# Output norm of an attention stage: the variance's addition and the product with the inverse root on GpSimd instead of VectorE

**Trace summary.** How to read it: one execution, slowest core, us unless ns; L and a number is a source line. 1 busy time by engine, 2 the same in 40 slices (tenths; PEclk the granted TensorE clock), 3 DMA queues, 4 the chain that set the end, 5 groups by cost and what they waited for, 6 DMA issues and landing times. The chain is left out here.

```text
span 498.6 us, 12246 instructions
## 1 busy us (share of the span) xinstructions
PE 453.1 (91%) x3935; PEld 317.5 (64%) x3935; DVE 419.2 (84%) x1151; ACT 298.6 (60%) x627; POOL 158.1 (32%) x205
## 2 busy tenths in 40 slices
PE   0799899999999798999999999986988999999996
PEld 0455555666666576779888888863645666666664
DVE  3678999999999964799999999964589999999996
ACT  3655555555556476687878777644745555555553
POOL 2258599800000244345546464534320000000000
PEclk9999999999999989999999999966999999999999
DMA  6000410000000000000000000000000000000002
GB/s 217 32 7 27 140 38 2 0 0 0 0 0 1 1 1 1 1 1 2 0 0 0 0 0 0 1 1 1 1 3 1 1 0 0 0 0 0 0 0 84
DMA packets 6703, 7.06 MB, mean 14 GB/s; under 512 B 818, under 2 KB 5170, under 8 KB 6676
## 3 DMA queue, kind: packets, MB, share of 16 engines
q1 hardware_dynamic: 6532, 6.33, 4.0%
q10 hardware_dynamic: 144, 0.39, 0.2%
HBM read 5.67 MB, written 1.05 MB: 13 GB/s over the span
## 5 line engine op out<-in xcount | busy, mean ns | idle before, releaser
L330 ACT ACTIVATE h_hi<-h 128x512 f16<-128x512 f32 x144 | 90.7, 630 | 132.7 <-DVE h L851 132.7
L851 DVE SCALAR_TENSOR_TENSOR h<-bank,gate_s 128x512 f32<-128x512 f32 x144 | 99.4, 690 | 32.1 <-ACT gate_s L325 27.5
L1226 PE MATMUL bank<-w_hi,h_hi 128*128 (+1 forms) x576 | 105.1, 219 | 13.3 <-DVE h_lo L857 6.7
L1240 PE MATMUL bank<-xt_hi,w_hi 128*128 128x512 f16 x288 | 111.8, 388 | 5.2 <-DVE xt_lo L773 4.2
L1241 PE MATMUL bank<-xt_hi,w_lo 128*128 128x512 f16 x288 | 111.7, 388 | 0.0
L1242 PE MATMUL bank<-xt_lo,w_hi 128*128 128x512 f16 x288 | 111.7, 388 | 0.0
L1226 PE MATMUL bank<-w_hi,h_lo 128*128 (+1 forms) x576 | 104.4, 219 | 0.0
L1226 PE MATMUL bank<-w_lo,h_hi 128*128 (+1 forms) x576 | 104.3, 219 | 0.0
L857 DVE TENSOR_TENSOR h_lo<-h,h_hi 128x512 f16<-128x512 f32 x128 | 92.5, 723 | 0.1
L840 DVE SCALAR_TENSOR_TENSOR x<-bank,wts,x 128x128 f32<-128x128 f32 x288 | 86.4, 342 | 2.0 <-POOL wts L573 1.4
L325 ACT ACTIVATE gate_s<-bank 128x512 f32<-128x512 f32 x144 | 83.6, 581 | 0.0
(11 more groups left out here) (166 smaller groups left out, 828.7 us busy)
## 6 DMA issues: line engine op xcount, KB each, us to landing
wf<-in_w_ffn SPq DMA_DIRECT2D x8, 384.0 KB, 3.4
x<-in_x SPq DMA_DIRECT2D x4, 256.0 KB, 4.7
out_dram<-x SPq DMA_DIRECT2D x4, 256.0 KB, 2.3
cst<-in_consts SPq DMA_DIRECT2D x1, 455.0 KB, 5.0
wf<-in_w_ffn ACTq DMA_DIRECT2D x1, 384.0 KB, 3.9
wqkvg<-in_w_qkvg SPq DMA_DIRECT2D x1, 256.0 KB
wslots<-in_w_slots SPq DMA_DIRECT2D x3, 64.0 KB
wo<-in_w_out SPq DMA_DIRECT2D x1, 64.0 KB
```

The lines of the kernel that those rows point to most:

```text
L330: act.activation(h_hi[:, g, ih, :], h32[:, ih, :], ACT.Copy).then_inc(hhi_done, 1)
L851: nc.vector.scalar_tensor_tensor(h32[:, ih, :], up_ps[ih][:, :], HS / (XS * WS), gate_s[:, ih, :], ALU.mult, ALU.mult).then_inc(hmul_done, 1)
L1226: i = mm(dst, hp[:, g, ih, c * P:(c + 1) * P], wcols(wp, e, at, D), start=(k == 0), stop=(k == 3 * IH - 1))
L1240: mm(ps[:, :], wcols(w_hi, e, at, P), xt_hi[:, ts], start=True, stop=False)
```

**Starting point.**

| | before |
|---|---|
| median of 3 runs (lowest to highest) | 497.86 us (497.74 to 500.94) |
| span of the profiled execution | 498.6 us |
| busy, whole span: PE / DVE / ACT / POOL | 453.1 / 419.2 / 298.6 / 158.1 us |
| busy, 245 to 265 us (attention loop): PE / DVE / ACT / POOL | 19.18 / 18.96 / 16.48 / 10.56 of 20 us |
| granted PE clock, 245 to 265 us | 1.00 |
| busy, 325 to 345 us (end of attention): PE / DVE / ACT / POOL | 14.12 / 11.61 / 7.88 / 8.07 of 20 us |
| granted PE clock, 325 to 345 us | 0.66 |

**Computes.**

```python
o = jnp.einsum('bhts,bhsd->bhtd', A, v)
o = o.transpose(0, 2, 1, 3)
g = (x @ Wg).reshape(B, T, H, Dv)
on = o * jax.lax.rsqrt(jnp.mean(o * o, axis=-1, keepdims=True) + EPS) * gnorm_w
o = on * g * jax.nn.sigmoid(g)
return o.reshape(B, T, H * Dv) @ Wo
```

**Patch.** ScalarE's square takes the factor 32 ** -0.5, so that its sum is the mean. The addition of epsilon goes from VectorE to GpSimd, as an addition of a constant tile, and so does the product of the gated output with the inverse root, which no longer needs a factor. In GpSimd's loop both stand at `root_o`, ahead of `qk_low`.

```diff
@@ scalar: o_square
-                act.activation(o_sq[:, :], o1[:, :], ACT.Square).then_inc(S["sq_done"], 1)
+                act.activation(o_sq[:, :], o1[:, :], ACT.Square, scale=DK ** -0.5).then_inc(S["sq_done"], 1)
@@ gpsimd
+            nc.gpsimd.memset(eps[:, :], EPS)
...
             def root_o(c, p, n):
 
+                pool.wait_ge(S["ss_done"], c + 1)
+                if n >= 1:
+                    pool.wait_ge(S["orstd_done"], c)
+                nc.gpsimd.tensor_tensor(o_var[:, :], o_ss[:, :], eps[:, :], ALU.add).then_inc(S["o_var_done"], 1)
                 pool.wait_ge(S["o_var_done"], c + 1)
                 if n >= 1:
                     pool.wait_ge(S["o3_done"], c)
                 nc.gpsimd.tensor_tensor(o_rstd[:, :], o_var[:, :], power[:, 0:H], ALU.pow).then_inc(S["orstd_done"], 1)
+
+            def apply_o(c, p, n):
+
+                pool.wait_ge(S["orstd_done"], c + 1)
+                pool.wait_ge(S["o2_done"], c + 1)
+                if n >= 1:
+                    pool.wait_ge(S["o_turned"], c)
+                nc.gpsimd.tensor_tensor(o3[:, :].rearrange("p (h d) -> p h d", h=H), o2[:, :].rearrange("p (h d) -> p h d", h=H),
+                                        o_rstd[:, :].unsqueeze(2).broadcast_to([P, H, DK]), ALU.mult).then_inc(S["o3_done"], 1)
@@ gpsimd: attn_step, and the same twice behind the loop
                 if end:
                     root_o(*end)
+                    apply_o(*end)
                 if front:
                     qk_low(*front)
@@ vector
             def norm_squares(c, p, n):
 
                 dve.wait_ge(S["sq_done"], c + 1)
+                if n >= 1:
+                    dve.wait_ge(S["o_var_done"], c)
                 nc.vector.reduce_sum(o_ss[:, :], o_sq[:, :].rearrange("p (h d) -> p h d", h=H), AX_X).then_inc(S["ss_done"], 1)
-
-            def norm_variance(c, p, n):
-
-                dve.wait_ge(S["ss_done"], c + 1)
-                if n >= 1:
-                    dve.wait_ge(S["orstd_done"], c)
-                nc.vector.tensor_scalar(o_var[:, :], o_ss[:, :], DK * EPS, None, ALU.add).then_inc(S["o_var_done"], 1)
-
-            def norm_apply(c, p, n):
-
-                dve.wait_ge(S["orstd_done"], c + 1)
-                dve.wait_ge(S["o2_done"], c + 1)
-                if n >= 1:
-                    dve.wait_ge(S["o_turned"], c)
-                nc.vector.scalar_tensor_tensor(o3[:, :].rearrange("p (h d) -> p h d", h=H), o2[:, :].rearrange("p (h d) -> p h d", h=H),
-                                               DK ** 0.5, o_rstd[:, :].unsqueeze(2).broadcast_to([P, H, DK]), ALU.mult,
-                                               ALU.mult).then_inc(S["o3_done"], 1)
@@ vector: attn_step, and the same twice behind the loop
                 if last:
                     prob_scale(*last)
-                if end:
-                    norm_variance(*end)
                 if front:
                     clip_slots(*front)
                 if last:
                     prob_invert(*last)
                 if mid:
                     sums_product(*mid)
-                if end:
-                    norm_apply(*end)
                 if mid:
                     sums_inverse(*mid)
```

More of the change, by code:

```diff
@@ L184, in macaron_kernel @@
         power = sb("power", [P, NC])
+        eps = sb("eps", [P, H])
         o2 = sb("o2", [P, D])
@@ L712, in _ @@
             root_o(*out14)
+            apply_o(*out14)
             tokens(2, 1, 2)
@@ L715, in _ @@
             root_o(*out15)
+            apply_o(*out15)
             tokens(2, 2, NG)
@@ L1131, in _ @@
             prob_scale(*fifteen)
-            norm_variance(*out14)
             prob_invert(*fifteen)
             centre(2, 0)
-            norm_apply(*out14)
             mask_a(*fifteen)
@@ L1141, in _ @@
             norm_squares(*out15)
-            norm_variance(*out15)
             moments(2, 2)
             centre(2, 1)
-            norm_apply(*out15)
             first = IH * SPF
```

**Predicted.** TensorE's order was taken to set a chunk's time; qk_low's delay beyond its room, 0.18 x 13 chunks, gives 497.9 + 2.3 = 500.2 us. Range 496.0 to 503.5, 8 times in 10; within 1%: 0.70, faster 0.11, slower 0.19.

**After the run.** About level: a run takes 0.43% more time than it did.

Twenty runs of each kernel: 501.64 us median after the change (498.96 to 503.32), 498.9 us before (497.71 to 502.24). The ratio is 1.0043 with a 95% interval of 1.0026 to 1.006, so the change costs 0.43%, 2.1 us of 498.9. The means, 501.03 and 498.98 us, differ by 2.1 us as well. The medians differ by 2.7, since the times of a kernel lie in clusters 1 to 2.5 us apart and a median falls into one of them or between two.

A forecast was written before the change was run, and what follows sets the result against it.

The forecast's parts named there:

- the main mechanism: Attention loop: GpSimd's addition and product land ahead of qk_low, which comes 0.8 us later and overruns its room before TensorE's turn.
- What leaves VectorE shortens nothing: Attention loop: the 0.76 us product and 0.2 us addition leaving VectorE shorten nothing by themselves; a chunk's time follows TensorE's order.
- The rival by which VectorE's relief would give 0.3 us a chunk and 494 us: Loop: VectorE's earlier masks and scales close small stalls inside TensorE's modelled durations, 0.3 us a chunk net, 494 us; no separate chance.
- The size in the loop: Attention loop: 0.18 us in each of 13 chunks where an output stage and a new chunk meet, 2.3 us.
- The later start: GpSimd in the loop: from rope's sum to qk_low's start about 1.9 us instead of 1.09, so 0.8 us later.
- The room: Loop, from qk_low's end to TensorE's load for the turn of q and k: 0.65 to 0.7 us, semaphore taken off.
- ring of engines: Loop: the remaining 0.1 to 0.2 us stretches the ring through ScalarE's copies, the next projection, the rope and GpSimd.
- A collision with VectorE's inverse: Loop: VectorE's inverse now collides with GpSimd's operations, another 0.3 us a chunk lost, 504 us; no separate chance.
- The tail stays as it is: Outside the 13 loop meetings: the head, the tail and both feed-forwards stay as they are, adding nothing.

**Why the prediction was right, and which of its terms were off.**

The prediction was 500.2 us from 497.9, 2.3 us slower, within 1%. Measured in twenty runs each: 501.64 us against 498.9, a ratio of 1.0043 (1.0026 to 1.006), 2.1 us slower. The direction and the main mechanism hold. That 2.3 us comes so near to the 2.1 is in part luck: the loop, which was to cost all of it, cost half, and the tail and a lower clock, both put at nothing, make up the rest.

**Main cause, in the loop: GpSimd is in series with TensorE.** GpSimd works its list in order, and the difference of q and k with their rounded parts, which TensorE's turn of q and k needs, stands behind the output norm in it. With addition and product ahead of it, it starts 1.7 us after the rope's sum instead of 1.1, takes 1.12 us instead of 0.83, and TensorE loads for the turn 0.05 us after it ends. There had been 0.77 us of room (0.82 us from its end to the first matmul of the turn, of which 0.05 remain at the least); the delay of 0.86 us uses it up and overflows by 0.09 us a chunk. From the first chunk's projection to the last one's it is 120.86 us instead of 119.73. With the change made in the loop alone this is 120.84, with the change everywhere but in the loop 119.71. With the addition alone on GpSimd, which stays inside the room, it is 119.76. With VectorE unchanged and GpSimd doing the same work besides, it is 123.06.

**"What leaves VectorE shortens nothing": right.** With addition and product left out altogether (so without the norm in the output), the same stretch took 119.69 us, and the kernel 499.9 us, ratio 1.0014 (0.998 to 1.0047). The rival by which VectorE's relief would give 0.3 us a chunk and 494 us falls with this. VectorE was busy 18.96 of 20 us in the loop and was still not what a chunk's time followed. In the changed kernel it waits 6.4 us in 12 chunks for TensorE's outputs, 2.1 before. Yet its relief is not worthless once GpSimd is late: with both engines doing the work the loop lost 3.3 us, with the work only moved 1.1, as GpSimd's product then takes 0.51 us, begun just behind VectorE's, and its root begins later in every other chunk: 0.2 us more of delay in the mean.

**The size in the loop: off by half.** It was put at 0.18 us a chunk in 13 chunks, 2.3 us; the loop lost 1.13 us up to the last projection, 0.09 in each of 12 chunks, and 0.14 in the thirteenth. Three terms were mis-sized. The later start was put at 0.8 us and was 0.56 in the mean: the addition took 0.20 us for 0.23, the product 0.40 for 0.46, GpSimd's instructions follow each other more closely than was reckoned, and in every other chunk before, the root had started 0.08 us later than in the one that was read, for VectorE's addition. The room was put at 0.65 to 0.7 us, from the weight load of the turn, and was 0.77, counted to its first matmul; the growth in three kernels fits the latter. And what was left out of the sum, 0.29 us by which the difference of q and k itself became longer, made up for most of that; without it the delay would have been 0.56 us, less than the room. So by this sum the loop would have lost nothing without the longer instruction; no run has the one without the other, and this share is worked out, not shown. Nor does a run show by which ring of engines the lost time goes on to the next chunk.

**A collision with VectorE's inverse, named as the danger that would cost 0.3 us a chunk more: it happens, on the other engine's side.** VectorE's inverse of the slot weights (128x512) went from 0.68 to between 0.77 and 0.86 us, which VectorE could spare; the loss was GpSimd's. What decides is which of two overlapping instructions has begun first:

| begun second | behind | by itself | took | ended after the first one's end |
|---|---|---|---|---|
| GpSimd's difference of q and k, before | VectorE's product of the slots, 0.12 us ahead | 0.67 us | 0.83 us | 0.53 us |
| the same, after the change | VectorE's inverse, 0.19 to 0.27 us ahead | 0.67 | 1.12 | 0.54 |
| VectorE's inverse, after the change | the norm's product, now on GpSimd | 0.68 | 0.86 | 0.55 |
| the norm's product on VectorE, before | GpSimd's difference | 0.29 | 0.76 | 0.15 |
| VectorE's product of the slots, norm left out | GpSimd's difference, 0.02 us ahead | 0.41 | 0.93 | 0.28 |

So the second ends its own length less about 0.13 us after the first, and the first is not lengthened by it: with the norm left out, GpSimd's difference begins first and takes 0.67 us, and in the one chunk where it began ahead of the inverse, with both engines making the norm's product, it took 0.71 and the inverse 1.16.

The Trainium skill, page "SBUF — State Buffer", section "Who interferes with whom", says that a VectorE instruction with two inputs in SBUF contends with a GpSimd instruction that reads SBUF, that the ports they share are an exclusive lock, and that the order of issue decides which of the two blocks. The durations above agree: each of the lengthened instructions began second, and the first kept its own length. One instruction doesn't fit: GpSimd's root of 128x4 elements is held up when it begins second (1.45 us), but VectorE's inverse, started 0.28 us into a root of 1.11 us, took its usual 0.69.

**"The tail stays as it is": wrong.** In the last step of attention the output norm follows the next layer norm's root on GpSimd, and TensorE waits for it by itself. From the last projection to the turn of that output it is 13.43 us instead of 12.49. With the change in this exit alone it is 13.28, with the change in the loop alone 12.63; so 0.8 us is the exit's own, and 0.14 comes from the thirteenth meeting of an output stage and a new chunk. The addition no longer runs on VectorE beside GpSimd's first root but behind it (about 0.35 us), and the second root takes 1.45 us instead of 1.14. With the addition alone moved the exit took 12.69 us, with the product alone 12.61: the long root comes only with both. Its place beside VectorE's inverse tells why: with both moved, the inverse starts 0.10 us ahead of the root and the root ends 0.86 us after it; with the product alone moved, the root starts 0.28 us ahead of the inverse and takes 1.11 us. No run moves the inverse by itself.

**What it comes to in the whole time.** At nearly the same mean granted clock, spans were 495.9 to 496.4 us before (0.990, 11 runs), 497.0 to 497.4 with the change (0.989 to 0.992, 7 runs) and 496.2 to 496.5 with the change in the exit only (0.989, 3 runs). Before's own spans fell by 4.7 us from a clock of 0.979 to 0.997 (498.7 to 494.0 us), 0.26 us for 0.001. Taken to before's mean clock by this slope, which makes them estimates, the mean spans are longer than before's by 1.7 us with the change (20 runs), 1.4 with the change in the loop only and 0.3 in the exit only (10 runs each). So the loop's 1.1 and 0.14 us arrive whole, and of the exit's own 0.8 some 0.3 does. The rest goes with the clock: its mean was 0.9862 in 44 runs before and 0.9844 in 20 after, an estimated 0.5 us. But those 44 runs were timed beside the experiments, and the 20 runs of before that stand beside the change have no clock on record. Whether the lower clock comes from the change or from the draw of the runs stays open.

**What to carry to other kernels.**

Before work moves from a full engine to an idle one, ask what stands behind it in the idle engine's list and who waits for that. Measure the room: from the end of the instruction that comes later to the start of its reader. Work up to that size is free (the addition, 0.1 us), the part above it is paid in full in each round (0.05, 0.09 and 0.28 us a chunk in three kernels). Count in what the move does to the length of the instruction that stands behind: here that was a third of the delay, and it hung on which VectorE instruction had begun just before it. The engine that is relieved gives nothing back if the round's time followed another one. Look at the end of a loop apart from its body, since there the same instructions stand in series with nothing to hide them.

**What was not expected of the hardware.**

- The same GpSimd instruction (128x256, f32 to f16) took 0.67 us where it began first, 0.83 behind a VectorE product of 0.41 us and 1.12 behind VectorE's inverse, which takes 0.68 us by itself; a VectorE instruction that began during it did not lengthen it. The root of 128x4 elements took 1.02 us in the loop and 1.45 in the exit.
- With a run's mean granted clock a kernel's span moved by more than this change: 493.9 to 500.6 us at 0.997 to 0.976, for the same program. A profiled run of the slower kernel was 1.4 us shorter than one of the faster.
